# MLP operands as float16 pairs under run-time scales, and a reordered second norm

## What was changed

The halves of both MLP weights, of the low band and of the hidden tiles become float16. The weights are scaled by powers of two that each core works out at run time from sums of squares: ten squares on ScalarE, two small matmuls against ones, and a few one-column operations on VectorE; the low band is scaled by 1024. The scales are undone in the GELU's scale and in the merge of the result. The taps of units 4 to 7 are added earlier, the first two low halves of the first weight move from GpSimd to VectorE, the second weight is split in four parts and not in two, the second norm is centred and squared one hidden tile sooner, and the last hidden tile's first layer is issued ahead of the second layer of an earlier tile. Declarations are left out.

```diff
-TAP_STEP = {1: 1, 3: 2, 4: 3}
+CHUNK_TAPS = {1: 1, 2: 2, 3: 3}
...
-MLP_SUM, MLP_MEAN, MLP_CENTRE, MLP_SQUARE, MLP_KEEP = 1, 5, (5, 6), (6, 7), 7
+MLP_SUM, MLP_MEAN, MLP_CENTRE, MLP_SQUARE, MLP_KEEP = 1, 5, (4, 5), (5, 6), 6
 MLP_SQ_SUM, MLP_SQ_SPLIT, MLP_VAR, MLP_GUESS, MLP_BAND, MLP_LOW = 7, 8, 10, 9, (10, 11), 12
 MLP_GAIN, MLP_GAIN_ROWS = (13, 15), (13, 14, 15, 16)
-MLP_W1_HIGH, MLP_W2_HIGH, MLP_W2_LOW = (3, 5), 1, 1
+MLP_W2_HIGH, MLP_W2_LOW, MLP_BAND_KEPT = {0: 1, 2: 2, 3: 3}, {0: 1, 3: 2, 13: 3}, (3, 4)
+LL_SCALE = 1024.0
+FROB, FROB_W2 = slice(0, 6), slice(6, 10)
...
+        frob = sb("mlp_squares", [P, FROB_W2.stop])
+        mlp_scale = sb("mlp_scales", [P, 12])
...
+    h_hi = sb("h_hi", [P, RING, T2], F16)
+    h_lo = sb("h_lo", [P, RING, T2], F16)
...
+    ll0_hi = sb("ll0_hi", [P, MT, T2], F16)
+    ll0_lo = sb("ll0_lo", [P, MT, T2], F16)
...
+    w2_hi = sb("w2_hi", [P, G, M2], F16)
+    w2_lo = sb("w2_lo", [P, G, M2], F16)
+    ll1_hi = sb("ll1_hi", [P, MT, T2], F16)
+    ll1_lo = sb("ll1_lo", [P, MT, T2], F16)
...
+    w1_lo = sb("w1_lo", [P, MT, HID], F16)
+    w1_hi = sb("w1_hi", [P, MT, HID], F16)
...
+        squared_w1 = staged[:, 0:MT * QH]
+        w1_by, w1_undo, h_by, h_undo, w2_by, w2_undo, out_undo = (mlp_column(k) for k in range(7))
...
     load_unit(6)
+    load_unit(7)
     wait(sp, k_full, 1, PAIRS)
-    sp.dma_start(w2[:, :, :], fc2_dram).then_inc(fc2_in, 16)
-    load_unit(7)
+    for k in range(2):
+        g = slice(k * G // 2, k * G // 2 + G // 2)
+        sp.dma_start(w2[:, g, :], fc2_dram[:, g, :]).then_inc(fc2_in[k], 16)
...
         pool.wait_ge(w1_hi_r, q + 1)
-        add(w1_lo[:, :, s], w1[:, :, s], w1_hi[:, :, s].bitcast(F32), ALU.subtract).then_inc(w1_lo_r, 1)
+        add(w1_lo[:, :, s], w1[:, :, s], w1_hi[:, :, s], ALU.subtract).then_inc(w1_lo_late, 1)
...
         k_low(1, j)
-    for q in range(2):
-        w1_low(q)
     for j in range(1, J):
...
         add(run, xb[:, 1, 0, :] if j == 1 else run, xb[:, 1, j, :], ALU.add).then_inc(t1.added, 1)
-    for q in (2, 3):
-        w1_low(q)
+        if j == 1:
+            w1_low(2)
+    w1_low(3)
     pool.wait_ge(t1.squared, 2)
...
             act.wait_ge(n1.sq_added, 3)
+            if b:
+                act.wait_ge(mlp_squared, 6)
         by = un_scale(V_PART) if p == PAIRS - 1 else k_gain[:, p:p + 1]
...
+    def squares_of(n, x, to, column, **more):
+        if n:
+            act.wait_ge(mlp_squared, n)
+        nc.scalar.activation(to, x, ACT.Square, accum_out=frob[:, column:column + 1],
+                             **more).then_inc(mlp_squared, 1)
+    def bias_squares(n):
+        squares_of(n, fc1b[:, :], squared_w1[:, 0:G], 5, scale=2.0 ** -5)
+    def w1_squares(n, q):
+        act.wait_ge(tap, (q + 1) * MT * (TAPS - 1))
+        squares_of(n, w1[:, :, q * QH:q * QH + QH], squared_w1.rearrange("p (m n) -> p m n", m=MT), q)
+    def staged_squares(n, u):
+        act.wait_ge(fc1_in[u % 2], 16 * (u // 2) + 16)
+        squares_of(n, fc1_st[:, u % 2, 1:3, :], squared_w1.rearrange("p (m n) -> p m n", m=MT), u - 3,
+                   scale=1.42)
+    def w2_squares(n, k):
+        act.wait_ge(fc2_in[k // 2], 16)
+        squares_of(n, w2[:, 4 * k:4 * k + 4, :], squared_w2[:, :].rearrange("p (g n) -> p g n", g=4),
+                   FROB_W2.start + k)
     def w1_high(q):
+        s = slice(q * QH, q * QH + QH)
         act.wait_ge(tap, (q + 1) * MT * (TAPS - 1))
-        copy(w1_hi[:, :, q * QH:q * QH + QH], w1[:, :, q * QH:q * QH + QH]).then_inc(w1_hi_r, 1)
+        act.wait_ge(w_scaled, 6 + 4)
+        if q < 2:
+            copy(w1_hi[:, :, s], w1[:, :, s], scale=w1_by).then_inc(w1_hi_r, 1)
+        else:
+            copy(w1[:, :, s], w1[:, :, s], scale=w1_by).then_inc(w1_scaled, 1)
+            act.wait_ge(w1_scaled, q - 1)
+            copy(w1_hi[:, :, s], w1[:, :, s]).then_inc(w1_hi_r, 1)
     def w2_high(k):
-        act.wait_ge(fc2_in, 16)
-        s = slice(k * G // 2, k * G // 2 + G // 2)
-        copy(w2_hi[:, s, :], w2[:, s, :]).then_inc(w2_hi_r, 1)
+        act.wait_ge(w_scaled, 6 + 7)
+        s = slice(4 * k, 4 * k + 4)
+        copy(w2_hi[:, s, :], w2[:, s, :], scale=w2_by).then_inc(w2_hi_r, 1)
...
             wait(act, m_full, 1, PAIRS)
-        copy(ll_hi[b][:, :, :], quad[b], scale=-0.25).then_inc(ll_hi_r.sem, 1)
+        copy(ll_hi[b][:, :, :], quad[b], scale=-0.25 * LL_SCALE).then_inc(ll_hi_r.sem, 1)
...
         wait(act, h_full, b, g + 1)
-        nc.scalar.activation(hbank[i % RING], hbank[i % RING], ACT.Gelu,
-                             bias=fc1b[:, g:g + 1]).then_inc(h_act.sem, 1)
+        nc.scalar.activation(hbank[i % RING], hbank[i % RING], ACT.Gelu, bias=fc1b[:, g:g + 1],
+                             scale=w1_undo).then_inc(h_act.sem, 1)
         act.wait_ge(h_act.sem, i + 1)
...
             act.wait_ge(h_used.sem, i - RING + 1)
-        copy(h_hi[:, i % RING, :], hbank[i % RING]).then_inc(h_hi_r.sem, 1)
+        copy(h_hi[:, i % RING, :], hbank[i % RING], scale=h_by).then_inc(h_hi_r.sem, 1)
...
             sum_high(t0.added, 1)
-        if t == 6:
-            sum_high(t0.sq_added, 1)
+        if t in (5, 6):
+            sum_high(t0.sq_added, t - 5)
         q_high(1, t)
-        if t == 1:
+        if t == 0:
             first_tap(4)
+        if t == 2:
+            wait(act, o_full, 0, J)
+            bias_squares(0)
+            w1_squares(1, 0)
         if t == 3:
...
             square(t0, xb[:, 0, :, :], sq_t0, t - 3)
-        if t == 4:
-            sum_high(t0.sq_added, 0)
         if t == 5:
             first_tap(5)
+        if t == 6:
+            w1_squares(2, 1)
     guess(t0, stat[0], 0, eps_t, guess_row, (n1.inv_dev, 2))
...
     gram_high(1)
+    first_tap(6)
+    staged_squares(3, 6)
     k_tile(1, 1)
     k_high(1, 1)
+    w1_squares(4, 2)
     k_tile(1, 2)
...
     block_diagonal(1)
-    first_tap(6)
+    first_tap(7)
+    staged_squares(5, 7)
     for p in range(PAIRS):
...
     w1_high(0)
+    w2_squares(6, 0)
     ll_high(0)
+    w1_high(1)
+    for k in range(1, 4):
+        w2_squares(6 + k, k)
+    w1_high(2)
+    w1_high(3)
     w2_high(0)
-    w1_high(1)
-    for m in range(MT):
-        keep_band(0, m)
     for i in range(2 * G):
         hidden(i)
-        if i == 0:
-            first_tap(UNITS - 1)
-        if i == MLP_W2_HIGH:
-            w2_high(1)
-        if i in MLP_W1_HIGH:
-            w1_high(2 + MLP_W1_HIGH.index(i))
+        if i in MLP_W2_HIGH:
+            w2_high(MLP_W2_HIGH[i])
+        if i in MLP_BAND_KEPT:
+            keep_band(0, MLP_BAND_KEPT.index(i))
         if i == MLP_SUM:
...
+    def w1_low(q):
+        s = slice(q * QH, q * QH + QH)
+        dve.wait_ge(w1_hi_r, q + 1)
+        wait(dve, qv_full, 1, 1)
+        stt(w1_lo[:, :, s], w1[:, :, s], w1_by, w1_hi[:, :, s], ALU.mult, ALU.subtract).then_inc(w1_lo_r, 1)
     def w2_low(k):
-        g = slice(k * G // 2, k * G // 2 + G // 2)
+        g = slice(4 * k, 4 * k + 4)
         dve.wait_ge(w2_hi_r, k + 1)
-        tt(w2_lo[:, g, :], w2[:, g, :], w2_hi[:, g, :].bitcast(F32), ALU.subtract).then_inc(w2_lo_r, 1)
+        stt(w2_lo[:, g, :], w2[:, g, :], w2_by, w2_hi[:, g, :], ALU.mult, ALU.subtract).then_inc(w2_lo_r, 1)
+    def half_exponent(k, cols):
+        n = 6 + 3 * k
+        total_sq, half_bits, bits = (mlp_column(8 + i) for i in range(3))
+        dve.wait_ge(w_spread, 3 + k + 1)
+        nc.vector.reduce_sum(total_sq, nbank[:, cols], AX.X).then_inc(w_bits, 1)
+        dve.wait_ge(w_bits, n + 1)
+        nc.vector.tensor_scalar(half_bits.bitcast(I32), total_sq.bitcast(I32), 0.5, None,
+                                ALU.mult).then_inc(w_bits, 1)
+        dve.wait_ge(w_bits, n + 2)
+        nc.vector.tensor_scalar(bits.bitcast(I32), half_bits.bitcast(I32), 0x7F800000, None,
+                                ALU.bitwise_and).then_inc(w_bits, 1)
+        dve.wait_ge(w_bits, n + 3)
+        return bits.bitcast(I32)
+    def power(to, bits, sign, exponent):
+        nc.vector.tensor_scalar(to.bitcast(I32), bits, sign, float(exponent * 2 ** 23), ALU.mult,
+                                ALU.add).then_inc(w_scaled, 1)
+    def fc1_scales():
+        bits = half_exponent(0, FROB)
+        power(w1_by, bits, -1.0, 200)
+        power(w1_undo, bits, 1.0, 44)
+        power(h_by, bits, -1.0, 195)
+        power(h_undo, bits, 1.0, 58)
+    def fc2_scales():
+        bits = half_exponent(1, FROB_W2)
+        power(w2_by, bits, -1.0, 200)
+        power(w2_undo, bits, 1.0, 54)
+        dve.wait_ge(w_scaled, 6 + 6)
+        tt(out_undo, h_undo, w2_undo, ALU.mult).then_inc(w_scaled, 1)
...
         nc.vector.reciprocal(k_inv[:, j:j + 1], k_sum[:, j:j + 1]).then_inc(k_inved.sem, 1)
-        gather(5 if b else 1)
+        if b == 0:
+            gather(1)
+        else:
+            add_tap(7, 1)
         wait(dve, ek_hi_r, b, PAIRS)
...
         wait(dve, quaded, b, 2)
-        stt(ll_lo[b][:, :, :], quad[b], -0.25, ll_hi[b][:, :, :].bitcast(F32), ALU.mult,
```

(86 more changed lines are left out.)

## What the kernel has to compute

```python
x = x + conv(_ln_c(x), w_qkv, w_proj, b_proj)      # norm over channels
#   qkv = w_qkv @ x; softmax of k over tokens, of q over head channels
#   out = w_proj @ ((q @ v^T) @ k) + b_proj
t = _to_tokens(x)
t = t + ffn(_ln_t(t), fc1_w, fc1_b, fc2_w, fc2_b)  # norm over channels of a token
#   ll, lh, hl, hh = haar(t); ll_up = interp(ll, 256 -> 512)
#   h = gelu(ll_up @ fc1_w.T + fc1_b)               # 2048 hidden
#   ll_new = h @ fc2_w.T + fc2_b; inverse haar
```

## Where the time went without the edit

| | |
|---|---|
| time, median of 3 | 308.45 us (308.23 to 309.37) |
| profiled execution: time, span | 309.81 us, 308.0 us |
| spans of the 8 cores | 303.4 to 308.0 us |
| granted clock of the 8 cores | 0.992 to 0.997 |
| TensorE matmul busy | 293.4 us (95%) |
| VectorE / ScalarE / GpSimd busy | 225.2 / 172.4 / 170.5 us |

### Profiler output for the unedited kernel

How to read it: one execution, slowest core, us unless ns; L and a number is a source line. 1 busy time by engine, 2 the same in 40 slices (tenths; PEclk the granted TensorE clock), 3 DMA queues, 4 the chain that set the end, 5 groups by cost and what they waited for, 6 DMA issues and landing times.

```text
span 308.0 us, 3655 instructions; the slowest of 8 cores (303.4 to 308.0 us)
## 1 busy us (share of the span) xinstructions
PE 293.4 (95%) x1338; PEld 187.3 (61%) x1338; DVE 225.2 (73%) x299; ACT 172.4 (56%) x240; POOL 170.5 (55%) x92
## 2 busy tenths in 40 slices
PE   6999899999999999999999999999799999999991
PEld 6744334444636866444444457788687878888871
DVE  0389999964989888765779828999999499622234
ACT  1247878685867601445545365735787967444430
POOL 0076849899971730899773140646454907992000
PEclk9999999999999999999999999999999999999998
DMA  6933677499040549341100403700000000033007
GB/s 84 333 136 65 189 218 161 69 308 354 9 136 0 150 85 236 105 44 34 34 2 0 136 3 151 255 3 2 0 0 0 2 0 1 2 136 137 1 0 272
DMA packets 25394, 29.68 MB, mean 96 GB/s; under 512 B 18464, under 2 KB 18592, under 8 KB 24480
## 3 DMA queue, kind: packets, MB, share of 16 engines
q1 hardware_dynamic: 25376, 29.45, 33.8%
HBM read 21.05 MB, written 4.19 MB: 82 GB/s over the span
## 4 chain that ended last, share of the span: by engine, by line
PE 72%; DVE 15%; ACT 4%; DMA 2%; issue 2%; POOL 2%; DVEq 1%; SPq 0%; POOLq 0%
PE ring L111 19%; PE ring L112 19%; PE ring L113 19%; DMA centred<-in_x 2%; PE qv_bank L111 2%; PE qv_bank L113 2%; PE qv_bank L112 2%; DVE w L1120 2%; PE ring L1443 2%; PE ring L1490 1%; DVE k_max L1074 1%; DVE centred L1026 1%; PE norm_bank L111 1%; DVE q_max L1088 1%; PE norm_bank L113 1%
## 5 line engine op out<-in xcount | busy, mean ns | idle before, releaser
L1199 DVE TENSOR_TENSOR h_lo<-ring,h_hi 128x512 fp32r<-128x512 f32 x32 | 21.8, 686 | 25.8 <-PE qv_bank L113 18.3
L839 ACT ACTIVATE ring<-ring,fc1b 128x512 f32<-128x512 f32 x32 | 21.1, 658 | 27.2 <-PE ring L113 27.2
L1120 DVE SCALAR_TENSOR_TENSOR w<-fc_staged,interp_taps,w 128x512 f32<-128x512 f32 x24 | 28.9, 1204 | 0.6
L111 PE MATMUL ring<-ek_hi,mt 128*128 128x512 f32 x64 | 25.6, 400 | 0.3 <-DVE ek_lo L1151 0.3
L113 PE MATMUL ring<-ek_hi,mt 128*128 128x512 f32 x64 | 24.9, 390 | 0.0
L112 PE MATMUL ring<-ek_lo,mt 128*128 128x512 f32 x64 | 24.9, 390 | 0.0
L111 PE MATMUL ring<-ll_hi,w_hi 128*128 128x512 f32 x64 | 24.9, 389 | 0.0
L112 PE MATMUL ring<-ll_lo,w_hi 128*128 128x512 f32 x64 | 24.9, 389 | 0.0
L113 PE MATMUL ring<-ll_hi,w_lo 128*128 128x512 f32 x64 | 24.9, 389 | 0.0
L111 PE MATMUL ring<-xn_hi,wq_hi 128*128 128x512 f16 x64 | 24.3, 380 | 0.6 <-ACT e_tmp L753 0.6
L519 POOL TENSOR_TENSOR ek_lo<-e_tmp,ek_hi 128x1024 fp32r<-128x1024 f32 x6 | 14.1, 2356 | 18.5 <-ACT ek_hi L671 18.5
(11 more groups left out here) (241 smaller groups left out, 808.7 us busy)
## 6 DMA issues: line engine op xcount, KB each, us to landing
fc_staged<-in_fc_rows SPq DMA_DIRECT2D x8, 1024.0 KB, 6.4
tokens<-in_x SPq DMA_DIRECT2D x2, 2048.0 KB, 13.3
out_dram<-tokens SPq DMA_DIRECT2D x8, 512.0 KB, 3.2
w<-in_fc_t SPq DMA_DIRECT2D x1, 2048.0 KB, 8.2
centred<-in_x SPq DMA_DIRECT2D x1, 1024.0 KB, 10.8
staged<-in_wqkv_t SPq DMA_DIRECT2D x1, 1024.0 KB, 12.7
staged_v<-in_wqkv_t SPq DMA_DIRECT2D x1, 1024.0 KB, 5.3
wp<-in_wproj_t SPq DMA_DIRECT2D x1, 1024.0 KB, 6.7
```

The source lines that it names most:

```text
L111: nc.tensor.matmul(out, a_hi, b_hi, start=start, stop=False, skip_group_check=skip)
L839: nc.scalar.activation(hbank[i % RING], hbank[i % RING], ACT.Gelu, bias=fc1b[:, g:g + 1]).then_inc(h_act.sem, 1)
L1120: stt(to, fc1_st[:, u % 2, i, :], coef[:, m, i:i + 1], to, ALU.mult, ALU.add).then_inc(tap, 1)
L1199: tt(h_lo[:, i % RING, :], hbank[i % RING], h_hi[:, i % RING, :].bitcast(F32), ALU.subtract).then_inc(h_lo_r.sem, 1)
```

## A guess before measuring

The prediction took TensorE to bound the kernel, busy 293.4 of the 308.0 us span. Its sum was 308.45 - 3.8 - 1.5 - 0.3 + 1.0 = 303.9 us, range 301.3 to 306.4 us.

## On the chip

Change in run time: +0.48%.

| | before | after |
|---|---|---|
| time, median of 7 | 309.16 us | 310.58 us |
| ratio to before, 95% interval | | 1.0048 (1.0031 to 1.0066) |
| profiled execution: time, span | 309.81 us, 308.0 us | 310.18 us, 308.4 us |
| spans of the 8 cores | 303.4 to 308.0 us | 304.5 to 308.4 us |
| granted clock of the 8 cores | 0.992 to 0.997 | 0.982 to 0.994 |

One of the 7 executions before and two of the 7 after were in a slower state, 2 to 8% longer; the medians hold them, the ratio does not.

The account below looks back on a forecast made before the run.

Parts of the forecast that it names:

- The format: In the 384 MLP matmuls on TensorE, float16 halves save 10 ns between starts each, 3.8 us in all.
- The sums of the second image's MLP norm: TensorE's stalls of 1.6 us and 0.4 us on sum_lo in the second norm shrink by 1.5 of 2.0 us.
- The price of the added work: Ten ScalarE squares and two short VectorE chains, in the second image's attention and the MLP's start, cost 1.0 us.
- The last hidden tile's earlier start: At the last hidden tile of the MLP, starting earlier gains 0.3 us at most.
- The rival for a slower kernel: At both scale matmuls, TensorE waits 6 us for squares, 1.5 us in chains: 311.4 us; slower by over 0.5%: 0.06.

## Review

### Why the prediction was wrong

The main cause of the outcome is one split in a late place. The change makes the last quarter of the second weight's low half after hidden tile 13 on VectorE. TensorE needs it for the second layer of tile 12, and waits 3.5 us for it on every core; on seven of the eight cores the granted clock fell to 0.50 during this wait or just behind it, for 3.4 us on five of them and 6.8 us on two (a mean of 0.88 and 0.76 over 14 us). With that one split moved behind tile 9, where VectorE stood idle for 2.6 us, the wait is gone, the clock stays at 1.00, and the ratio to before goes from 1.0048 to 0.9912: 1.36% of 309 us, or 4.2 us (2.9 to 5.5 us, an estimate from the two intervals). From the GELU of tile 0 to that of tile 18 the core that kept its clock took 51.3 us and with the split moved 47.9 us, which is the wait itself; the other cores took 52.8 to 54.2 us.

The step that failed is that the prediction's sum had no term for this. It knew the split only as a piece of work ahead of one sum of the norm, which the change halves, and so as part of a gain. It put nothing for where each of the four pieces stands in VectorE's queue and which tile reads it.

Point by point:

- The format was to give 3.8 us (384 matmuls, 10 ns less each). Right in mechanism and size: the kernel before with float16 halves alone took 305.86 us against 309.15 us, 3.6 us by the ratio, with an interval of 2.1 to 5.2 us. It did not harm the clock.
- The sums of the second image's MLP norm were to stall TensorE 1.5 us less, of 2.0 us. This step failed too. Of the 2.0 us, 0.4 us was misread: that wait stands at 124 to 129 us, in the norm of the first image's MLP input, ahead of a sum that the change leaves in its place, and is there after it as well (0.5 us). The other wait, for the sum of the rows, was 1.6 us on the profiled core and 0.3 to 1.6 us over the eight, and it is gone on all eight, as forecast. But two others came in its place on every core, 1.3 us for the sum of the squares and 0.8 us for the low half of a hidden tile. The prediction counted what the change took off VectorE and GpSimd, but ScalarE carries the same chain: a GELU and a high half for each tile, the squares, the guess of the deviation. In the 20 us from the first GELU on it was busy 17.0 to 17.9 us before and 19.7 us after, and each of its two steps per tile grew by 87 or 88 ns. With constants in place of the run-time scales, and the split as late as it was, the wait for the squares is gone on every core and the other is 0.4 us.
- The price of the added work, 1.0 us, named the ten squares and the two chains of one-column operations. Net of what the change moved, they cost nothing that shows: the first GELU starts at a median of 208.3 us over the cores before and 208.2 us after, and the wait of 0.3 us for `ek_lo` is gone. The two chains took 0.9 and 1.7 us on VectorE, where 1 us each was estimated. The real price stood in a place that the sum did not have at all, the scale operand in all 32 tiles. With the split moved, constants in its place took the kernel to 304.11 us: 2.0 us by the ratios (0.5 to 3.5 us, an estimate from the two intervals), and 1.6 us by the stretch from tile 0 to tile 18.
- The last hidden tile's earlier start, at most 0.3 us: no run isolates it, but the traces agree. From the GELU of tile 30 to the last matmul every core takes 8.5 us before, 8.1 us with the format alone and 7.7 us in the changed kernel. A GELU, a high half and a low half stood in the chain ahead of the last matmuls before and do not after.
- The rival for a slower kernel, squares exposed at the two scale matmuls, was not what happened either: no wait for them shows. The 6% that the prediction gave to a slower kernel rested on that, so the slower kernel did not come by its way.

In sum, by the ratios: format -3.6 us, one-column scales +2.0 us, late split and clock +4.2 us. The kernel with the split moved and constant scales lies 1.1 us under the format alone, which is what the remaining parts of the change may be worth (moved taps, smaller splits, earlier centring, last tile). The intervals of these two runs overlap, but the stretch from tile 0 to tile 18 says the same: 46.2 to 46.4 us against 47.3 to 47.9 us. Together: -3.6 + 2.0 + 4.2 - 1.1 = +1.5 us, the measured 0.48%. The terms add up by construction, as each is the step from one measured kernel to the next; each alone is uncertain by 1.3 to 1.8 us either way.

The Trainium skill bears on two of these points. "ScalarE: Activation LUTs", What ACT_TABLE_LOAD costs, says that each [128,1] operand of an activation adds about 93 ns to one with immediates. The traces agree: 746 against 657 ns for the GELU and 687 against 597 ns for the high half. "TensorE: Matmul & The Clock Gate", HAM oscillation, in the Trainium skill says that a long enough idle gap brings the array back to its lower clock and that the matmuls after it then pay. The traces agree on seven of the eight cores, with a clock of 0.50 at the 3.5 us wait; core 4 kept 1.00 behind the same wait, and why is not shown. With the wait filled with matmuls or taken away, all cores stay at 1.00.

### What to carry to other kernels

When work is cut into pieces and spread over a loop, write down for each piece the step that reads it and the moment at which its engine's queue comes to it; a piece may be small and still be made later than the step that reads it. An operand read from a tile in place of a constant costs in every iteration; ask whether its engine carries the loop's tightest chain, even where another engine is the busiest. A wait of TensorE of a few microseconds should be priced with the slower matmuls behind it, and a core that kept its clock in the same trace shows how much that is.

### What the runs showed of the hardware

- The same 3.5 us wait cost some cores their clock and not others: core 4 stayed at 1.00, cores 1 and 7 were at 0.76 over the stretch from 248 to 262 us, the other five at 0.88. Waits of 1.3 and 0.8 us alone, in the kernel with the split moved, cost no core its clock.
- A float32 matmul of rounded operands (128x512) starts every 0.227 us and a float16 one every 0.216 us: 2.72 against 2.59 us for the 12 matmuls of a hidden tile. Over 32 tiles that makes 4.2 us, an estimate, where the format alone gave 3.6 us.
- A VectorE step on a one-column operand costs more too: the low half of a hidden tile took 748 ns with it and 688 ns with a constant.
- The last split took 1.28 us where GpSimd was idle and 2.33 us behind tile 9, where GpSimd was adding rows (one core of either kernel); it was still free there, as VectorE had been waiting for ScalarE.
